# Weights, x and cached keys laid out transposed by the host in a two-layer attention kernel

## What was changed

The host lays out x, all weights and the key cache so that the loads land transposed. Cached keys come in by 16 transfers of a page each, issued by SyncE at addresses read from the block table, where GpSimd gathered them by rows. The transposes of cached keys and weights are gone from TensorE (`k_cache_T`, `w_T`, the two in `kv_proj`, `prep_unit`, `x_T`). The mask row is built once and loaded by a broadcast, where VectorE built it in each group. The sign of the rotary weights for q is turned and the score step scales and takes a minimum, so that the exponential uses it as its bias directly. Normalising moves from ScalarE to VectorE; low parts of cached keys, cached values and weights move from VectorE to GpSimd. The order of the four engines' lists in a turn changes.

```diff
             def load_keys(kv, b, j):
...
+                for i in range(NPP):
+                    sp.dma_start(kraw[:, j, i * PAGE:(i + 1) * PAGE],
+                                 kc[bass.ds(pages[i] + kv * PAGES, 1)].rearrange("a d s -> d (a s)")).then_inc(
+                                     k_in[j], 16)
...
+        "kc": np.asarray(inputs["L1_cond_k_cache"]).transpose(2, 0, 3, 1).reshape(KVH * PAGES, HD, PAGE),
...
             def exps(t, j, h):
-                act.wait_ge(bias_ready, 4 * g + h + 1)
-                nc.scalar.activation(pr[:, h, :], pr[:, h, :], ACT.Exp, bias=nbias[:, h:h + 1],
-                                     scale=rq[:, j, h:h + 1], accum_out=sums[:, h:h + 1]).then_inc(exp_done, 1)
+                act.wait_ge(min_done, 4 * g + h + 1)
+                nc.scalar.activation(pr[:, h, :], pr[:, h, :], ACT.Exp, bias=mins[:, h:h + 1], scale=-1.0,
+                                     accum_out=sums[:, h:h + 1]).then_inc(exp_done, 1)
...
+            def normalise(t, j, h, d=0):
+                g = 2 * t + j + d
+                dve.wait_ge(rinv_ready, 4 * g + h + 1)
+                nc.vector.tensor_scalar(pr[:, h, :], pr[:, h, :], rinv[:, h:h + 1], None,
+                                        ALU.mult).then_inc(normalised, 1)
```

TensorE's turn:

```diff
                     if nxt:
-                        q_T(t, j, on)
+                        q_T(t, j)
+                        k_new_T(t, j)
                     if this:
                         probs_T(t, j, 1)
                     if prev:
-                        out_proj(t, j)
-                    if nxt:
-                        k_new_T(t, j)
+                        out_proj(t, j, wo_on)
                     if this:
                         probs_T(t, j, 2)
-                    if after:
-                        k_cache_T(t, j, s if j == 1 else None)
-                    if s is not None:
-                        w_T(t, j, s)
```

VectorE's turn, from the third head's sum on:

```diff
                     if this:
                         head_sum(t, j, 2)
+                        normalise(t, j, 2)
+                    if nxt:
+                        k_rope(t, j)
                     if prev:
                         o_lo_out(t, j)
                     if this:
-                        head_max(t, j, 3)
                         probs_lo(t, j, 0)
-                    if nxt:
-                        k_rope(t, j)
...
+                        head_min(t, j, 3)
                     if nxt:
                         q_T_lo(t, j)
                         k_new_lo(t, j)
```

GpSimd's turn:

```diff
-                    nxt, after = there(t, j, 1), there(t, j, 2)
+                    this, nxt, after = (there(t, j, d) for d in (0, 1, 2))
+                    if this:
+                        values_cache_lo(t, j)
+                    if nxt:
+                        k_cache_lo(t, j)
+                        q_tables(t, j)
                     if after:
-                        gather_keys(((t + 1) % PAIRS) * 2 + j, j, t + 1)
-                    if nxt:
-                        q_tables(t, j)
...
-                        gather_values(t, j)
+                        gather_values(((t + 1) % PAIRS) * 2 + j, j, t + 1)
                     if nxt:
                         k_scale(t, j)
+                        q_scale(t, j)
+                    if j == 0 and wo_on:
+                        wo_rest(t - 1)
+                    if j == 1 and wqkv_on:
+                        wqkv_rest(t + 1)
+                    if nxt:
                         values_new_lo(t, j)
-                        q_scale(t, j)
```

More of the change, by code:

```diff
@@ L35 @@
 QW = REP * HD
-PAGE, NPP = 32, 16
+PAGES, PAGE, NPP = 64, 32, 16
 CACHE = PAGE * NPP
@@ L45 @@
 UNITS = REP * TILES // 4
-CTX = 4 * HD + 8
+CTX = 4 * HD
 HL = ER + EXPERTS
 EPS = 1e-6
-NEG = -1e30
+MASKED = 1e30
 LANG_BIAS = 5.0
@@ L102, in build @@
         kr1, kr2, kr, ksq = (kwork[:, i, :] for i in range(2, 6))
-        maxs, nbias, sums, rinv = (small[:, 4 * i:4 * i + 4] for i in range(4))
+        mins, sums, rinv = (small[:, 4 * i:4 * i + 4] for i in (0, 2, 3))
         ssq = small[:, 16:24].rearrange("p (j h) -> p j h", j=2)
@@ L121, in build @@
         hgT = [woT[:, 1, :, 1 + i, :] for i in range(2)]
+        prflat = pr[:, :, :].rearrange("p j n -> p (j n)")
+        w0raw = [prflat[:, c * DM:(c + 1) * DM] for c in range(KT)]
+        raraw = mask[:, 0, 0:KT * HL]
         hl = pr[:, 2:4, :].rearrange("p j n -> p (j n)")[:, 0:ROWS * HL].rearrange("p (b n) -> p b n", b=ROWS)
+        hgb = rope[:, 1, :].rearrange("p (b n) -> p b n", b=ROWS // 2)
+        mrow = kwork[0:ROWS, 2:6, :].rearrange("p a n -> p (a n)")
         gwork = mask[:, 1, 0:7 * ROWS * EXPERTS].rearrange("p (a n) -> p a n", n=ROWS * EXPERTS)
@@ L156, in build @@
             sem(n) for n in ("kv_copied", "k_squared", "rk_ready", "kr_ready"))
[L157 to L162, removed]
+        min_done, exp_done, rinv_ready, normalised = (
+            sem(n) for n in ("min_done", "exp_done", "rinv_ready", "normalised"))
+        vc_split, vn_split, added = (sem(n) for n in ("vc_split", "vn_split", "added"))
+        x_in, rope_in, k_in, v_in, mask_in = ([sem(f"{n}{j}") for j in range(2)] for n in
+                                              ("x_in", "rope_in", "k_in", "v_in", "mask_in"))
+        wqkv_in, wo_in = sem("wqkv_in"), sem("wo_in")
         held = sem("held")
@@ L191, in hold @@
             eng.sem_inc(held, 1)
[L195 to L207, removed]
-        NPREP = len(prep)
[L209 to L216, removed]
+        prep = [(lb, [lbT[:, a, :] for a in range(2)])]
+        for c in range(KT):
+            prep.append((wq[c], [wqT[:, 0, a, c, :] for a in range(2)]))
+        for c in range(0, KT, 2):
+            prep.append((wkv[c:c + 2].rearrange("c p n -> p c n"),
+                         [wkvT[:, 0, a, c:c + 2, :].rearrange("p c n -> p (c n)") for a in range(2)]))
+        for h in range(REP):
+            prep.append((wo[h], [woT[:, 0, a, h, :] for a in range(2)]))
+        NPREP = len(prep)
+        stage = [wraw[:, 0, 0:QW], wraw[:, 1, 0:QW], mask[:, 0, 0:QW], qwork[:, 4, :]]
+        NS = len(stage)
+        beside_row = [range(2 * b, min(2 * b + 2, NPREP)) for b in range(ROWS)]
         gated_bank = [halves[0], bO[:, :]]
@@ L270, in load_consts @@
                 sp.dma_start(ints[:, 8:16], lang.partition_broadcast(P)).then_inc(consts_in, 16)
-                sp.dma_start(wn[:, 0, :], qn.partition_broadcast(P)).then_inc(consts_in, 16)
-                sp.dma_start(wn[:, 2, :], kn.partition_broadcast(P)).then_inc(consts_in, 16)
+                sp.dma_start(wnorm[:, 0, :], qn.partition_broadcast(P)).then_inc(consts_in, 16)
+                sp.dma_start(wnorm[:, 2, :], kn.partition_broadcast(P)).then_inc(consts_in, 16)
                 sp.dma_start(sint[:, 0:HD // 2], invf.partition_broadcast(P)).then_inc(consts_in, 16)
-            def load_weight(i):
[L276 to L285, removed]
+                sp.dma_start(lens8[:, 0:1].bitcast(I32), lens.unsqueeze(1)).then_inc(consts_in, 16)
@@ new lines, in load_xraw @@
+            def load_xraw(b):
+                if b >= 4:
+                    sp.wait_ge(a_lo, b - 3)
+                sp.dma_start(xraw[b % 4], xt[b]).then_inc(xraw_in[b % 4], 16)
+            def load_weight(i):
+                src, _ = prep[i]
+                if i >= NS:
+                    sp.wait_ge(prep_lo, i - NS + 1)
+                elif i == 2:
+                    sp.wait_ge(w0_lo, KT + 1)
+                dst = stage[i % NS]
+                if len(src.shape) == 3:
+                    dst = dst.rearrange("p (c n) -> p c n", c=2)
+                sp.dma_start(dst, src).then_inc(prep_in[i % NS], 16)
@@ L287, in load_row @@
             def load_row(b):
                 sp.dma_start(acc[:, b, :], x[b]).then_inc(row_in[b], 16)
+            load_xraw(0)
+            for c in range(2):
+                sp.dma_start(w0raw[c], w0[c]).then_inc(w0_in[c], 16)
+            load_xraw(1)
             load_row(0)
-            for i in range(KT):
-                load_weight(i)
+            load_consts()
+            load_xraw(2)
+            load_weight(0)
+            load_weight(1)
+            load_xraw(3)
             load_row(1)
-            for i in range(KT, N0):
-                load_weight(i)
+            load_weight(3)
@@ L296, in _ @@
+            load_weight(2)
             load_row(2)
[L297 to L301, removed]
+            load_xraw(4)
+            load_row(3)
+            load_weight(4)
+            load_weight(5)
+            load_xraw(5)
+            load_row(4)
+            load_weight(6)
+            load_weight(7)
+            load_xraw(6)
+            load_row(5)
+            load_weight(8)
@@ L304, in _ @@
+            load_weight(9)
+            load_xraw(7)
+            load_row(6)
+            load_row(7)
+            load_weight(10)
+            sp.wait_ge(mrow_ready, 1)
+            sp.dma_start(mask_d, mrow).then_inc(mrow_out, 16)
             half_hd = HD // 2
```

(275 more changed lines are left out.)

356 lines of the change are left out of this document (151 added, 205 removed).

## The computation

```python
q = jnp.einsum('bsd,ed->bse', x, Wq).reshape(bsz, seqlen, HQ, D)     # k and v likewise
q = _rope(_rmsnorm(q, q_norm_w), pos)                                 # k likewise
kc = k_cache[block_table].reshape(bsz, L, HK, D)                      # 16 pages of 32 keys in each row
k_all = jnp.concatenate([kc, k], axis=1)
scores = jnp.einsum('bqhd,bkhd->bhqk', q, k_all) * SCALE
scores = jnp.where(valid[:, None, None, :], scores, -1e+30)           # valid: cached keys below cache_seqlens
probs = jax.nn.softmax(scores, axis=-1)
o = jnp.einsum('bhqk,bkhd->bqhd', probs, v_all).reshape(bsz, seqlen, HQ * D)
return jnp.einsum('bse,de->bsd', o, Wo)                               # added to x
```

## Baseline

| what | before |
| --- | --- |
| median of 3 runs (lowest to highest) | 1262.63 us (1261.76 to 1262.64) |
| span of the profiled execution | 1264.6 us |
| PE busy (matmul) | 1215.5 us, 96% |
| DVE (VectorE) busy | 1004.8 us, 79% |
| ACT (ScalarE) busy | 935.5 us, 74% |
| POOL (GpSimd) busy | 859.8 us, 68% |
| chain that ended last, share of PE | 86% |
| granted PE clock, 400 to 620 us | 1.00 of full |
| PE busy, 400 to 620 us | 218.57 of 220 us |
| DMA share, mean GB/s, 400 to 620 us | 0.30, 93 |

### Profiler output for the unedited kernel

The page is one execution under the profiler, slowest core; times in us unless marked ns, Lnnn a source line. Parts: engine busy times, 40 slices in busy tenths (PEclk is TensorE's granted clock), DMA queues, the critical chain, the costliest instruction groups (busy, mean ns, idle before and its releaser), DMA issues.

```text
span 1264.6 us, 27744 instructions
## 1 busy us (share of the span) xinstructions
PE 1215.5 (96%) x7292; PEld 1069.6 (85%) x7292; DVE 1004.8 (79%) x2451; ACT 935.5 (74%) x1926; POOL 859.8 (68%) x1110
## 2 busy tenths in 40 slices
PE   8979999999999999999999999999999999999997
PEld 6757888888888888888888888888888888888885
DVE  5788687888788888888888888788888888888874
ACT  3347687787787877877888777788777878777774
POOL 0756777777677777777777776777777767767740
PEclk9999999999999999999999999999999999999999
DMA  6553233223222332333233322322333232212200
GB/s 199 134 188 98 67 99 102 78 88 98 85 77 98 102 99 67 100 100 95 66 100 100 101 73 89 102 83 79 98 102 97 69 97 90 78 55 94 95 22 25
DMA packets 70760, 116.50 MB, mean 92 GB/s; under 512 B 26697, under 2 KB 34249, under 8 KB 70737
## 3 DMA queue, kind: packets, MB, share of 16 engines
q1 hardware_dynamic: 54352, 82.62, 20.2%
q0 software_dynamic: 16384, 33.59, 9.1%
HBM read 107.77 MB, written 8.39 MB: 92 GB/s over the span
## 4 chain that ended last, share of the span: by engine, by line
PE 86%; DVE 5%; issue 4%; POOL 2%; SPq 1%; ACT 1%; DMA 1%; DVEq 0%; POOLq 0%; ACTq 0%
PE bO L390 10%; PE bO L392 10%; PE bO L391 10%; PE bT L539 10%; PE two_banks L390 6%; PE two_banks L392 6%; PE two_banks L391 6%; PE bQ L390 5%; PE bQ L391 5%; PE bQ L392 5%; PE bW L529 2%; PE bK L481 2%; PE bW L516 2%; PE bK L392 2%; PE bK L391 2%
## 5 line engine op out<-in xcount | busy, mean ns | idle before, releaser
L1288 POOL DMA_INDIRECT vraw<-in_L_cond_v_cache,kidx x256 | 249.1, 973 | 154.8 <-DVE vs L880 95.3
L1278 POOL DMA_INDIRECT kraw<-in_L_cond_k_cache,kidx x256 | 251.6, 983 | 95.6 <-issue 95.0
L745 ACT ACTIVATE pr<-pr,small 128x640 f32<-128x640 f32 x256 | 235.6, 920 | 42.6 <-DVE small L1062 29.5
L1055 DVE CUSTOM_DVE_ANT_0 pr<-two_banks,mask 128x640 f32<-128x640 f32 x256 | 209.6, 819 | 60.3 <-PE two_banks L392 53.1
L750 ACT ACTIVATE pr<-pr,small 128x640 f32<-128x640 f32 x256 | 210.2, 833 | 17.4 <-DVE small L1068 16.3
L880 DVE TENSOR_TENSOR pt<-bT,pt 128x512 fp32r<-128x512 f32 x320 | 212.7, 681 | 1.2 <-ACT pt L651 1.2
L651 ACT ACTIVATE pt<-bT 128x512 fp32r<-128x512 f32 x320 | 187.5, 607 | 27.0 <-PE bT L539 27.0
L539 PE MATMUL bT<-ident,pr 128*128 128x128 f32 x1280 | 181.4, 272 | 2.7 <-ACT pr L750 1.8
L390 PE MATMUL two_banks<-kT,qT 128*128 128x320 f32 x512 | 171.8, 336 | 5.1 <-DVE pt L880 1.4
L539 PEld LDWEIGHTS bT<-ident,pr 128*128 128x128 f32 x1280 | 150.3, 140 | 13.9 <-ACT pr L750 2.0
L392 PE MATMUL two_banks<-kT,qT 128*128 128x320 f32 x512 | 158.7, 310 | 0.0
(11 more groups left out here) (187 smaller groups left out, 3034.4 us busy)
## 6 DMA issues: line engine op xcount, KB each, us to landing
xs<-xT_scratch SPq DMA_DIRECT2D x62, 512.0 KB
rope<-rope_scratch SPq DMA_DIRECT2D x64, 256.5 KB, 3.5
wraw<-in_L_cond_Wo SPq DMA_DIRECT2D x29, 256.0 KB, 2.9
wraw<-in_L_cond_Wq SPq DMA_DIRECT2D x28, 256.0 KB
kraw<-in_L_cond_k_cache,kidx POOLq DMA_INDIRECT x256
vraw<-in_L_cond_v_cache,kidx POOLq DMA_INDIRECT x256, 2.6
xT_scratch<-pt SPq DMA_DIRECT2D x6, 512.0 KB, 2.7
acc<-in_x SPq DMA_DIRECT2D x8, 256.0 KB, 7.5
```

Source lines behind the costliest of these rows:

```text
L745: nc.scalar.activation(pr[:, h, :], pr[:, h, :], ACT.Exp, bias=nbias[:, h:h + 1], scale=rq[:, j, h:h + 1], accum_out=sums[:, h:h + 1]).the ...
L1055: nc.vector.tensor_tensor_reduce(out=pr[:, h, :].rearrange("p (a n) -> p a n", a=2), in0=bS, in1=mask[:, j, :].rearrange("p (a n) -> p a n ...
L1278: nc.gpsimd.indirect_dma_start(kraw[:, j, c, :], None, key_rows, bass.IndirectOffsetOnAxis(ap=kidx[:, j, c:c + 1], axis=0)).then_inc(k_in[ ...
L1288: nc.gpsimd.indirect_dma_start(vraw[:, j, c, :], None, value_rows, bass.IndirectOffsetOnAxis(ap=kidx[:, j, c:c + 1], axis=0)).then_inc(v_i ...
```

## Measured

New time over old: 1.1311, so slower.

The changed kernel took 1427.76 us (median of 4, 1425.80 to 1428.24) against 1262.2 us for the kernel before on the same chip: a ratio of 1.1311, 95% interval 1.1291 to 1.133. It is slower by 165.6 us.

A forecast was written before the change was run, and what follows sets the result against it. TensorE was taken to bound the loop over 64 groups; a 2.6 us wait per group against some 72 us of removed transposes gave net 1.4 us in some 62 groups, 87 us slower: 1350 us, range 1270 to 1390.

The forecast's parts named there:

- A wait for the rotated key in every group, which nothing gives back: TensorE, new key's transpose ahead of the output projection: waits 2.6 us per group for GpSimd's factor behind four gathers.
- The failed step: Loop total: the 2.6 us wait against the removed transposes, net about 1.4 us slower in some 62 groups, 87 us.
- The removed transposes count in full: TensorE in the loop: about 1.2 us less in 56 groups, half in the last 8, some 72 us together.
- The prologue counted as even: Before the loop: transposes lost and GpSimd subtractions gained were taken to cancel.
- The strongest way to the other side: GpSimd reaches the factor before TensorE reaches the key's transpose; removed transposes count alone, about 1190 us; chance of faster 0.2.

## Review

### Why the prediction was right in its direction and wrong in its size

The main cause of the slowdown is the order of GpSimd's list: the new key's root-mean-square factor is computed behind an index update and four gathers, 6.2 us, while TensorE now asks for the rotated key already before the output projection. With that one call moved ahead of the gathers, and nothing else changed, the kernel took 1187.06 us instead of 1427.76, less than the 1262.2 us of the kernel before. Slower was forecast, but 1427.76 us lies above the stated 1270 to 1390.

- *A wait for the rotated key in every group, which nothing gives back: right.* The forecast was 2.6 us in 62 groups, 161 us; the profile shows 2.23 us in most groups and 144.5 us in all. Measured by runs the wait is worth 167.5 us at the full clock: 1354.56 us with the wait filled by useless transposes, less the 1187.06 us without a wait. From key transpose to key transpose most groups took 19.3 us in the one and 16.7 in the other, 2.6 us apart.
- *The failed step: the sum counted the wait as idle time alone.* It left out that TensorE runs slower after a pause. The forecast 1350 us was the price of the wait at the full clock, and with the pause filled, so that the clock stayed at 1.00, the kernel took 1354.56 us. The changed kernel as it is took 73.2 us more. Its granted clock was 0.92 in the loop, and 0.54 over an output projection behind a wait of 2.23 us, whose matmuls started every 0.43 us instead of 0.23: that is the lower of the clock's two levels, 1.2 against 2.4 GHz. The Trainium skill ("TensorE: Matmul & The Clock Gate", Part 1: The HAM clock gate) says that a gate halves the clock depending on how busy the array has lately been. The traces agree: 0.92 with pauses of 2.23 us, 1.00 with pauses of 0.48 us. The changed kernel's own groups show the same price: the six that kept the whole clock took 19.2 to 19.4 us, as with the wait filled, and the 54 long ones 20.7 us on average, some 1.4 us more each.
- *The removed transposes count in full: right, and their sum too small.* The forecast was 72 us, about 1.2 us a group. Most groups fell from about 17.9 to 16.7 us with the factor first, so those 1.2 us are there. But the stretch from the loop's first scores to the end took 1183.2 - 101.4 = 1081.8 us with the factor first, before 1264.6 - 86.3 = 1178.3 us, so the rest of the change is worth 96.5 us there. Waits of the kernel before that are gone belong to it, such as the 11.0 us ahead of its value products; its last groups, for which half of the gain was forecast, took 18.7 us and now 16.6.
- *The prologue counted as even: wrong.* The loop starts 17 us later (15 us with the factor first). In the trace the first rotary table is issued behind 32 page transfers of 0.56 us on SyncE, and GpSimd waits 13.09 us for it. No run tried another order there.
- *The strongest way to the other side, about 1190 us if the factor came before TensorE's arrival: right as a condition.* It needed one call moved: 1187.06 us. That the figure is so near is partly luck, since the loop gave 24.5 us more than the 72 and the prologue took 15 back. The same luck is in the 1350 us against the 1354.56 us of the filled wait. The chance of 0.78 for slower was put on the right side.

The terms add up: the kernel before took 1263 us beside these runs; less 76 us (what the change brings without the wait, the longer prologue included), plus 167.5 for the wait, plus 73.2 for the clock, that gives 1428 us. Each term is a difference of two measured times, so the sum closes by construction.

### What to carry to other kernels

When an operation moves earlier in the list of the engine that bounds a kernel, add up the lists of all its producers from the last common event, as they stand in the new order, and compare with the time at which the consumer arrives: a producer at 64% busy can still be late, since what counts is what stands in front of it in its own list. A wait on TensorE can cost more than its idle time, here 73.2 us on top of 167.5, if the granted clock falls behind it, so price it at both clock levels and look at the clock of the stretch that follows. Transposes that the host can do by layout were worth their full time on a saturated TensorE once the order let them count.

### What the runs showed of the hardware that was not expected

- One pause of 2.23 us in a group of some 19 to 21 us was enough to bring the granted clock to 0.50 to 0.64, from the key's transpose through most of the output projection, in 55 of 61 groups (the first and two others had waited longer). The other six kept 1.00, and what picks them was not settled. One pause of 0.48 us in a group (the wait filled) or 0.40 us (the key's transpose back behind the output projection) left it at 1.00 from 400 to 620 us.
- VectorE's normalising of 128x640 took 0.55 us in most places, but 1.45 us beside GpSimd's two-input subtractions (in the run with the key's transpose back behind the output projection):

```profile
522.19 1.45 DVE L1043 TENSOR_SCALAR pr<-pr,small 128x640 f32<-128x640 f32 x1
...
525.64 0.55 DVE L1043 TENSOR_SCALAR pr<-pr,small 128x640 f32<-128x640 f32 x1
```

  GpSimd subtracted from 522.00 to 523.29 and from 523.26 to 524.80 us, and was idle from there to 526.06. The Trainium skill ("GPSIMD Engine Reference", 1. Specifications) says that GpSimd's interfaces to SBUF are shared with VectorE, with contention when VectorE's instruction runs in a 2-port mode or has two SBUF inputs. The overlap in time agrees with sharing, though no run here set the two apart and no view shows the mode of this instruction. With the factor computed ahead of the gathers these instructions took a mean of 855 ns, against 570 ns in the changed kernel, and TensorE was still busy for 219.97 of 220 us.
- A page transfer of 16 KB (128 pieces of 128 bytes) costs SyncE 0.51 to 0.56 us of issue, 8.2 to 8.3 us for most groups' 16. In the loop this hid behind TensorE (busy for 219.97 of 220 us with the factor ahead of the gathers); in the prologue, by the trace, it did not.
